# A pre-norm decoder layer on one core: self-attention's output projection folded into the value weights

## The diff under test

softmax(s) (x Wv + bv) Wo + bo is written as softmax(s) (x (Wv Wo)) + (bv Wo + bo), since each row of the softmax sums to 1. Wv Wo is computed once in the projection phase in f32: four f32 transposes of Wv, a copy to SBUF, four f32 matmuls into PSUM, and from there the high and low bf16 parts. The bias row bv Wo is made by two more f32 matmuls, whose left side is bv spread over 128 columns, and is added to b_out. The values then come out already projected, and the weighted sum of a tile is multiplied with the row's reciprocal sum and added to the residual by one VectorE instruction that reads PSUM. The context's bias, its transposes, its copy and its projection are gone from every tile. W_out and the biases are now among the inputs that the first weight operations wait for.

```diff
--- before.py
+++ after.py
@@ -139,6 +139,8 @@
         xn = m.sb("xn", [P, NC, TPC * D], F32, st)
         xnT = m.sb("xnT", [P, 2, 2, KC, CH], BF16, st)
         whl = m.sb("w_qkv_hl", [P, 2, KC, 3 * D], BF16, st)
+        wvT = m.sb("w_v_T", [P, KC, D], F32, st)
+        bv = m.sb("b_v_cols", [P, KC, P], F32, st)
         p_t = m.pb("p_t", [P, KC, CH], F32, st)
         p_qk = m.pb("p_qk", [P, 2 * KC, CH], F32, st)
         p_v = m.pb("p_v", [P, TPC, D], F32, st)
@@ -147,6 +149,9 @@
         s_tr, s_xh, s_xl = m.sem("transposed", st), m.sem("xnT_high", st), m.sem("xnT_low", st)
         s_wh, s_wl = m.sem("w_qkv_high", st), m.sem("w_qkv_low", st)
         s_mm, s_hi, s_lo = m.sem("projected", st), m.sem("high_ready", st), m.sem("low_ready", st)
+        s_wt, s_wT, s_bv = m.sem("w_v_transposed", st), m.sem("w_v_T_ready", st), m.sem("b_v_spread", st)
+        s_wv, s_wvh, s_wvl = m.sem("w_v_out", st), m.sem("w_v_high", st), m.sem("w_v_low", st)
+        s_bo, s_br = m.sem("bias_out", st), m.sem("bias_rows", st)
         NOUT = 2 * KC + 1
         with nc.Block() as block:
             @block.sync
@@ -189,10 +194,19 @@
                         rows(c - 1)
                     if c == 1:
                         v.wait_ge(s_wh, 1)
-                        v.tensor_tensor(whl[:, 1], m.w_qkv[:], whl[:, 0], ALU.subtract).then_inc(s_wl, 1)
+                        v.tensor_tensor(whl[:, 1, :, 0:2 * D], m.w_qkv[:, :, 0:2 * D], whl[:, 0, :, 0:2 * D],
+                                        ALU.subtract).then_inc(s_wl, 1)
                         low_xnT(0)
+                    if c == 0:
+                        v.wait_ge(m.s_w, 16 * m.EARLY)
+                        v.tensor_copy(bv[:], m.b_qk[:, 2 * KC:3 * KC, None].to_broadcast([P, KC, P])).then_inc(s_bv, 1)
+                    if c == 2:
+                        v.wait_ge(s_wvh, 1)
+                        v.tensor_tensor(whl[:, 1, :, 2 * D:], p_v[:, KC:2 * KC, :], whl[:, 0, :, 2 * D:],
+                                        ALU.subtract).then_inc(s_wvl, 1)
+                        v.wait_ge(s_bo, 1)
+                        v.tensor_tensor(m.b_rows[:], p_v[:, 0, :], m.b_rows[:], ALU.add).then_inc(s_br, 1)
                 rows(NC - 1)
-                v.wait_ge(m.s_w, 16 * m.EARLY)
                 for c in range(NC):
                     low(c)
 
@@ -200,12 +214,12 @@
             def _(g):
                 for c in range(NC):
                     layernorm_power(g, m, s_ln, s_pow, c)
-                g.wait_ge(m.s_w, 16 * m.EARLY)
+                g.wait_ge(s_br, 1)
                 for c in range(NC):
 
                     xs = m.x_res[:, c * TPC * D:(c + 1) * TPC * D].rearrange("p (t d) -> p t d", d=D)
                     g.wait_ge(s_xn, (c + 1) * TPC)
-                    g.tensor_tensor(xs, xs, m.b_rows[:, None, D:2 * D].to_broadcast([P, TPC, D]), ALU.add
+                    g.tensor_tensor(xs, xs, m.b_rows[:, None, :].to_broadcast([P, TPC, D]), ALU.add
                                     ).then_inc(s_bias, 1)
 
             @block.scalar
@@ -217,8 +231,12 @@
                     a.copy(xnT[:, c % 2, 0], p_t[:]).then_inc(s_xh, 1)
 
                 a.wait_ge(m.s_w, 16 * m.EARLY)
-                a.copy(whl[:, 0], m.w_qkv[:]).then_inc(s_wh, 1)
+                a.copy(whl[:, 0, :, 0:2 * D], m.w_qkv[:, :, 0:2 * D]).then_inc(s_wh, 1)
+                a.wait_ge(s_wt, 1)
+                a.copy(wvT[:], p_v[:, 0:KC, :]).then_inc(s_wT, 1)
                 copy_xnT(0)
+                a.wait_ge(s_wv, 1)
+                a.copy(whl[:, 0, :, 2 * D:], p_v[:, KC:2 * KC, :]).then_inc(s_wvh, 1)
                 for c in range(NC):
                     for k in range(2 * KC):
                         a.wait_ge(s_mm, c * NOUT + k + 1)
@@ -242,8 +260,29 @@
                                                 xn[:, c, j * D + k * P:j * D + (k + 1) * P], m.ident[:])
                     last.then_inc(s_tr, 1)
 
+                def value_weights():
+
+                    pe.wait_ge(s_wT, 1)
+                    for o in range(KC):
+                        for k in range(KC):
+                            last = pe.matmul(p_v[:, KC + o, :], wvT[:, k, o * P:(o + 1) * P], m.w_out[:, k, :],
+                                             start=(k == 0), stop=(k == KC - 1))
+                    last.then_inc(s_wv, 1)
+                    pe.wait_ge(s_bv, 1)
+                    for k in range(KC):
+                        last = pe.matmul(p_v[:, 0, :], bv[:, k, :], m.w_out[:, k, :],
+                                         start=(k == 0), stop=(k == KC - 1))
+                    last.then_inc(s_bo, 1)
+
                 products = [(wp, xp, k) for wp, xp in PASSES for k in range(KC)]
+                pe.wait_ge(m.s_w, 16 * m.EARLY)
+                for k in range(KC):
+                    for o in range(KC):
+                        last = pe.transpose(p_v[:, k, o * P:(o + 1) * P],
+                                            m.w_qkv[:, o, 2 * D + k * P:2 * D + (k + 1) * P], m.ident[:])
+                last.then_inc(s_wt, 1)
                 transposes(0)
+                value_weights()
                 pe.wait_ge(s_wl, 1)
                 for c in range(NC):
                     pe.wait_ge(s_xl, c + 1)
@@ -258,6 +297,9 @@
                         transposes(c + 1)
                     if c:
                         pe.wait_ge(s_lo, c * NOUT)
+                    else:
+                        pe.wait_ge(s_wvl, 1)
+                        pe.wait_ge(s_br, 1)
                     for j in range(TPC):
                         for i, (wp, xp, k) in enumerate(products):
                             last = pe.matmul(p_v[:, j, :], xnT[:, c % 2, xp, k, j * P:(j + 1) * P], whl[:, wp, k, 2 * D:],
@@ -272,8 +314,6 @@
         p32 = m.sb("p32", [P, T], F32, st)
         pp = [m.sb(f"pp{r}", [P, T], BF16, st) for r in range(2)]
         ppT = m.sb("ppT", [P, NC, 2, TPC * P], BF16, st)
-        ctx_n = m.sb("ctx_n", [P, D], F32, st)
-        ctxT = m.sb("ctxT", [P, KC, P], F32, st)
         mx4 = m.sb("mx4", [P, NC], F32, st)
         mx1 = m.sb("mx1", [P, 1], F32, st)
         neg_max = m.sb("neg_max", [P, 1], F32, st)
@@ -284,11 +324,9 @@
         p_s = m.pb("p_s", [P, NC, CH], F32, st)
         p_t = m.pb("p_pt", [P, 2, 2 * TPC * P], BF16, st)
         p_o = m.pb("p_o", [P, D], F32, st)
-        p_y = m.pb("p_y", [P, 2, D], F32, st)
         s_s, s_max, s_exp = m.sem("scores", st), m.sem("max_ready", st), m.sem("exp_done", st)
         s_split, s_tr, s_pt = m.sem("split", st), m.sem("p_transposed", st), m.sem("pT_ready", st)
-        s_pv, s_ctx, s_ct = m.sem("pv_done", st), m.sem("ctx_ready", st), m.sem("ctx_transposed", st)
-        s_ctT, s_y, s_add = m.sem("ctxT_ready", st), m.sem("y_ready", st), m.sem("added", st)
+        s_pv, s_add = m.sem("pv_done", st), m.sem("added", st)
         s_v = m.sem("dve_chain", st)
         NV = 10
         s_zero, s_zs = m.sem("zeroed", st), m.sem("slots_zeroed", st)
@@ -322,7 +360,7 @@
                 def values(i, g):
                     pe.wait_ge(s_pt, 2 + i * NC + g + 1)
                     if g == 0:
-                        pe.wait_ge(s_ctx, i + 1)
+                        pe.wait_ge(s_add, i + 1)
                     for b in range(TPC):
                         kt = g * TPC + b
                         for n, (a, w) in enumerate(PASSES):
@@ -337,20 +375,6 @@
                         if g + 1 < NC:
                             transposes(i, g + 1)
                         values(i, g)
-
-                def context_T(i):
-                    pe.wait_ge(s_ctx, 1 + i + 1)
-                    pe.wait_ge(s_add, i + 1)
-                    for k in range(KC):
-                        last = pe.transpose(p_y[:, 0, k * P:(k + 1) * P], ctx_n[:, k * P:(k + 1) * P], m.ident[:])
-                    last.then_inc(s_ct, 1)
-
-                def project(i):
-                    pe.wait_ge(s_ctT, i + 1)
-                    for k in range(KC):
-                        last = pe.matmul(p_y[:, 1, :], ctxT[:, k, :], m.w_out[:, k, :],
-                                         start=(k == 0), stop=(k == KC - 1))
-                    last.then_inc(s_y, 1)
 
                 scores(0)
                 scores(1, range(NC - 1))
@@ -361,20 +385,13 @@
                     scores(i, range(NC - 1))
                     transposes(i - 1, 0)
                     scores(i, (NC - 1,))
-                    context_T(i - 2)
                     weigh(i - 1)
-                    project(i - 2)
                 transposes(NT - 1, 0)
-                context_T(NT - 2)
                 weigh(NT - 1)
-                project(NT - 2)
-                context_T(NT - 1)
-                project(NT - 1)
 
             @block.vector
             def _(v):
                 v.sem_inc(s_split, NC)
-                v.sem_inc(s_ctx, 1)
                 v.sem_inc(s_add, 1)
 
                 def maxima(i):
@@ -395,22 +412,16 @@
                         v.wait_ge(s_v, i * NV + NC + 2 + g)
```

(52 more changed lines are left out.)

## What the kernel has to compute

```python
def _L0_attn_ref(x, W_qkv, b_qkv, W_out, b_out):      # x: 1 x 2048 x 256, one head
    D = 256
    qkv = x @ W_qkv + b_qkv
    q, k, v = jnp.split(qkv, 3, axis=-1)
    scores = jnp.einsum('bqd,bkd->bqk', q, k) / math.sqrt(D)
    attn = jax.nn.softmax(scores, axis=-1)
    ctx = jnp.einsum('bqk,bkd->bqd', attn, v)
    return ctx @ W_out + b_out

x = x + _L0_attn_ref(_layernorm(x, axis=-1), W_qkv, b_qkv, W_out, b_out)
x = x + _L0_xattn_ref(_layernorm(x, axis=-1), ctx_1024, ctx_1024, Wq, Wk, Wv, Wo)
x = x + _L0_ffn_ref(_layernorm(x, axis=-1), ...)
```

## The kernel as it stood

| what | value |
|---|---|
| time, median of 3 runs (lowest to highest) | 1216.06 us (1214.12 to 1218.0) |
| the profiled execution's own time | 1215.73 us |
| its span | 1214.0 us |
| mean granted TensorE clock | 0.958 |
| TensorE matmul busy | 1110.5 us (91%) |
| VectorE busy | 789.8 us (65%) |
| ScalarE busy | 504.2 us (42%) |
| GpSimd busy | 257.9 us (21%) |

### One profiled run, no edit

The page is one execution under the profiler, slowest core; times in us unless marked ns, Lnnn a source line. Parts: engine busy times, 40 slices in busy tenths (PEclk is TensorE's granted clock), DMA queues, the critical chain, the costliest instruction groups (busy, mean ns, idle before and its releaser), DMA issues. The chain is left out here.

```text
span 1214.0 us, 23047 instructions
## 1 busy us (share of the span) xinstructions
PE 1110.5 (91%) x8522; PEld 700.4 (58%) x8542; DVE 789.8 (65%) x1570; ACT 504.2 (42%) x664; POOL 257.9 (21%) x192
## 2 busy tenths in 40 slices
PE   3789999998859999999999999988999999999992
PEld 1557776776522333334333333268988888888981
DVE  5666666665859988888888887037645444444454
ACT  2344554554311466666666666833112111211220
POOL 3200000001400344244052334014640000000046
PEclk9899999999975999999999999987999999999996
DMA  6050000000295708635573420113951111111124
GB/s 202 1 200 1 0 0 0 0 0 27 92 174 115 132 2 278 80 87 186 127 131 106 174 70 2 70 70 142 424 190 53 43 52 43 52 43 52 35 83 143
DMA packets 59519, 111.73 MB, mean 92 GB/s; under 512 B 6014, under 2 KB 47935, under 8 KB 55999
## 3 DMA queue, kind: packets, MB, share of 16 engines
q1 hardware_dynamic: 56382, 102.46, 29.2%
q0 software_dynamic: 3072, 8.39, 2.1%
HBM read 66.40 MB, written 44.43 MB: 91 GB/s over the span
## 5 line engine op out<-in xcount | busy, mean ns | idle before, releaser
L859 DVE TENSOR_REDUCE mx_part<-p_ring 128x1 f32<-128x512 f32 (+4 forms) x640 | 333.8, 576 | 51.4 <-PE p_ring L762 32.6
L817 ACT ACTIVATE pw<-p_st 128x1024 f32<-128x1024 f32 (+4 forms) x296 | 258.1, 919 | 167.5 <-PE p_st L733 166.6
L762 PE MATMUL p_ring<-ks,qs 96*128 96x512 bf16 (+4 forms) x640 | 202.0, 357 | 21.1 <-DMA qs<-q_parts 12.9
L762 PEld LDWEIGHTS p_ring<-ks,qs 96*128 96x128 bf16 x640 | 59.1, 98 | 189.7 <-DVE mx_part L859 138.5
L733 PE MATMUL p_st<-qs,ks 98*128 98x512 bf16 (+4 forms) x592 | 159.2, 356 | 1.8 <-ACT pw L817 1.1
L1447 ACT ACTIVATE h<-p_h 128x1024 f32<-128x1024 f32 x52 | 53.2, 1023 | 231.0 <-PE p_h L1061 231.0
L750 PE MATMUL p_acc<-pw,vg 128*32 128x512 f32 (+4 forms) x1184 | 142.9, 555 | 2.5 <-POOL pw L845 2.0
L1061 PE MATMUL p_h<-xT,w_sb 128*128 128x256 bf16 x1104 | 124.6, 273 | 1.4 <-DVE xT L1459 0.4
L1074 PE MATMUL p_y<-w_sb,xhl 128*128 x1104 | 124.3, 273 | 0.0
L1061 PEld LDWEIGHTS p_h<-xT,w_sb 128*128 x1104 | 107.1, 98 | 16.6 <-issue 4.0
L1074 PEld LDWEIGHTS p_y<-w_sb,xhl 128*128 128x128 bf16 x1104 | 107.0, 98 | 12.0
(11 more groups left out here) (159 smaller groups left out, 1322.9 us busy)
## 6 DMA issues: line engine op xcount, KB each, us to landing
w_img<-w_shared SPq DMA_DIRECT2D x18, 1024.0 KB, 5.1
w_sb<-w_img SPq DMA_DIRECT2D x8, 2048.0 KB, 19.8
xhl<-in_L_ffn_routed_up SPq DMA_DIRECT2D x8, 1024.0 KB, 7.7
xhl<-in_L_ffn_routed_down SPq DMA_DIRECT2D x8, 1024.0 KB, 8.8
xb<-x_slots SPq DMA_DIRECT2D x26, 256.0 KB, 2.7
x_slots<-zeros SPq DMA_DIRECT2D x23, 256.0 KB, 3.3
y_slots<-ysb SPq DMA_DIRECT2D x23, 256.0 KB, 2.2
ks<-k_parts SPq DMA_DIRECT2D x24, 208.0 KB, 7.7
```

The lines of the kernel that those rows point to most:

```text
L762: last = pe.matmul(bank[:, 0:w], qs[0:STACK, g % 2, h * T + i * P:h * T + (i + 1) * P], ks[0:STACK, g % 2, h * KT + k0:h * KT + k0 + w], s ...
L817: a.activation(pw[0:keys[j], n % PRING, 2 * pair:2 * pair + 2, off:CH], p_st[0:keys[j], pair, :, off:CH], ACT.Exp, scale=1.0 / 4.0).then_i ...
L859: v.reduce_max(mx_part[:, h * TPC + i % TPC, k0 // CH:k0 // CH + 1], bank[:, 0:w], AX_X).then_inc(s_taken, 1)
```

## On the chip

Change in run time: -1.6%.

| what | before | after |
|---|---|---|
| time, median (lowest to highest) | 1216.03 us (1214.12 to 1218.0), 4 runs | 1196.9 us (1194.96 to 1198.42), 4 runs |
| ratio to before, 95% interval | | 0.9842 (0.9819 to 0.9865) |
| span of the profiled execution | 1214.0 us | 1194.0 us |
| mean granted TensorE clock | 0.958 | 0.958 |

The kernel is 19.1 us faster; the interval reaches from 16.4 to 22.0 us.

The account below looks back on a forecast made before the run. The prediction took self-attention to be bound by TensorE. Its terms, 18.3 us in the loop plus 4.5 us at the end less 2.5 us at the start, save 20.3 us, giving 1195.8 us, range 1190 to 1201.5 us.

Parts of the forecast that it names:

- Direction: Whole kernel: faster at chance 0.96, the same 0.02, slower 0.02.
- cause: Self-attention: TensorE bounds each tile's 13.33 us; VectorE and ScalarE have slack, so their saved work is off the path.
- the loop's: Self-attention loop: f32 projection and most transposes leave each tile, 1.31 us over 14 passes, 18.3 us saved.
- the end's: End of self-attention: a 1.40 us TensorE wait, one projection and the last tile's serial chain go, 4.5 us saved together.
- the start's: Projection phase: VectorE's bias spreading and waits for folded weights and bias row delay the second chunk, about 2.5 us lost.
- The later phases: Code behind self-attention: moves earlier as it is; its clock may shift a few us either way.
- The way to a slower kernel: Softmax loop held at 13.3 us by VectorE and ScalarE, end gives nothing, start loses 5 us: 1221 us; slower 0.02.

## Review

### Why the prediction was right

The forecast was 1195.8 us within 1190 to 1201.5 us; 1196.9 us was measured. Direction and cause held. Of the three terms of the sum the loop's was too large, the end's was close, and the start's came out at its number by other steps than the forecast's, which is luck. In the two traces 15.2 us in the loop plus 4.0 us at the end less 2.5 us at the start make 16.7 us; the rest of the measured 19.1 us is not traced to the change.

**The cause: TensorE's own time in each tile.** The forecast said that the loop of self-attention is held by TensorE, so that the f32 transposes and the f32 projection of a tile are saved in full, while the VectorE and ScalarE work beside them is worth nothing. Both halves hold. With only TensorE's share put back into the changed kernel (in each tile two f32 transposes and two f32 matmuls, on constant data and waiting for nobody), the period went back from 12.25 to 13.33 us and the time from 1196.9 to 1212.99 us, ratio 0.9984 to before. With only VectorE's and ScalarE's share put back, 0.41 us each in a tile, the period stayed at 12.24 us. The loop's gain, 15.2 us, is the main part of the 19.1 us, and its cause is TensorE's f32 work.

**The loop term was too large: 18.3 us forecast, 15.2 us measured.** The forecast priced the removed TensorE work of a tile at 1.31 us, over 14 passes; the period fell by 1.08 us. That price was the mis-sized step. It was taken from the listed durations of the bursts, 1.03 us for the projection and part of 0.38 us for the transposes. Such a duration runs to the end of the last matmul, and the next burst has started by then. What TensorE gives up is the distance from the burst's start to the start of what follows it: 0.86 us and 0.22 us, read where both were put back. The kernel before had this distance too: its projection starts at 275.13 us, is listed with 1.03 us, and is followed by transposes at 275.99 us, 0.86 us later. The section "Step-by-step: what each phase is for" of "TensorE: Matmul & The Clock Gate" in the Trainium skill says that one matmul's drain overlaps the fill of the next, so that back-to-back matmuls cost less than a single one's latency suggests. The trace agrees: the f32 matmuls of 256 columns last 380 ns each and follow each other every 215 ns (0.86 us over four records).

**The end of the phase: 4.5 us forecast, 4.0 us measured.** From the loop's end to the next phase it was 13.26 us and is 9.30 us. With TensorE's share alone put back it is 10.27 us, so 0.97 us is TensorE's time. The other 3.0 us are, by subtraction, the serial chain of the last tiles: normalise, transpose, copy, project, add, with one engine waiting for the other. TensorE's wait of 1.40 us before the transposes of the last tile but one, which the forecast counted among the savings, was not saved in full: TensorE now waits 1.04 us there, for the addition that frees the context's PSUM tile.

**The start: 2.5 us lost, as forecast, but by other steps.** The forecast had VectorE wait for the folded weights and the bias row before it went on to the second chunk of rows, and put the loss down to this. VectorE waited for neither. It came to its rows for that chunk 1.27 us late: about 0.13 us because its first instruction started later, 0.20 us for spreading the bias, and 0.93 us for the low parts of the folded weights and the bias row. The shorter split of the other weights, 0.53 us less, gave nothing back, as VectorE then waited 1.97 us in place of 1.44 us for ScalarE's copy. TensorE's six f32 matmuls took 3.3 us (4.1 and 4.0 us in two of the experiments) against 3.1 us forecast, and cost nothing that can be seen: the 24 bf16 matmuls behind them took 5.34 us in place of 8.04 us, and TensorE then waited 9.07 us for VectorE in place of 6.09 us. The scores began 0.86 us late. The other 1.7 us in this trace came from the clock, which fell to 0.5 (1.2 GHz) from about 79.5 to 82.5 us and did not in the kernel before. That is no price of the folding: with the projection phase of before put under the new self-attention, the clock fell too, at about 69.5 to 73 us, at the same cost of 1.7 us, and with VectorE's and ScalarE's share put back it did not fall there at all. Over five traces, three with the folding and two without, it costs 1.14 us of VectorE's time, and the first scores come 1.4 us later on average. The agreement of 2.5 us with the forecast is thus luck.

**The later phases: taken as unchanged, up to a few us of clock; this held.** The two profiled spans differ by 20.0 us, of which 3.4 us lie in code that the change doesn't touch. Over five traces this same code took 921.4 to 928.7 us, so the 3.4 us cannot be counted as a gain of the change. Part of the scatter goes with the clock: the 243 us of the routed experts at clock 1.00 became 245 us at 0.99 in the trace with 928.7 us. What decides where the clock falls stays open.

**The way to a slower kernel** was a loop that VectorE and ScalarE hold at 13.3 us, with 1221 us. The changed kernel's own period of 12.25 us rules it out, and with 0.41 us of work put back on either engine the period was 12.24 us.

### What to carry to other kernels

Where one engine runs without a gap, price removed work by the distance from its start to the next burst's start, not by its listed duration; here this is 1.08 us in each tile against 1.41 us listed. A product that every tile makes with the same right side is worth folding into the weights ahead: six f32 matmuls once, 3.3 to 4.1 us, and 1.14 us of VectorE's time stood for 32 f32 matmuls and as many transposes. Read a total beside the stage's own period: the period was the same to 0.01 us with 0.41 us of side work added, while the runs of one kernel scatter by 3 to 6 us, and code that nobody changed took 921.4 to 928.7 us. And where a term of a forecast comes out right, check its path in more than one trace: 1.7 of the 2.5 us lost at the start were a clock stretch that comes and goes.

### What the runs showed of the hardware that was not expected

- A stretch of matmuls can be shorter with other TensorE work right ahead of it. In the three traces with f32 matmuls in front, 24 bf16 matmuls of 512 columns took 5.34 us each time; in the two where TensorE had been idle for 2.45 us, they took 8.04 and 6.94 us. TensorE ended the chunk at 28.12, 29.02 and 28.64 us with the f32 matmuls and at 29.84 and 28.58 us without them, so their 3.3 to 4.1 us were about paid back. The section "What you observe" of "TensorE: Matmul & The Clock Gate" in the Trainium skill describes first matmuls that run slower than later ones; the traces agree with that, as about the first 12 of the matmuls of 8.04 us came every 0.43 us and those of 5.34 us every 0.22 us.
- The granted clock in the profile does not show this: it stands at 1.00 from 22 to 27 us with the matmuls 0.43 us apart, a distance that they otherwise have where it is 0.50 (39.6 to 44 us). At the start of these traces the distance between matmuls tells more than the granted clock.
- The granted clock fell to 0.5 in the middle of busy self-attention in the changed kernel (about 79.5 to 82.5 us, TensorE busy 1.00 us of each us), after an idle stretch of 1.98 us up to 77.97 us. In two of the experiments (TensorE's share put back, and the projection phase of before) it fell instead 0.7 and 0.9 us behind the start of the first scores, ahead of which TensorE had been idle for 2.66 us. The kernel before had both idle stretches, 2.66 and 1.98 us, and its clock stayed at 1.00 from 66 to 92 us. What decides this stays open.
